# Expert choice of a two-layer tower computed by batch inside the sparse attention, instead of in a stage after it

## What was changed

The routing of a batch moves into the steps of the attention. All engines' steps are now written out (no loop). In step b, TensorE turns and multiplies the routed rows of batch b - 2, ScalarE copies them, and VectorE picks; GpSimd makes the scales of the second norm for one batch at a time with first_scales (22 short operations in a chain, shared with an earlier stage), where before a VectorE and ScalarE helper (moments) made all 32 at once. VectorE writes the normalised rows straight to YA, where before GpSimd copied them there.

```diff
-def sparse_attention(nc, g):
+def sparse_attention(nc, g, YA, chosen, router_wT, router_b):
...
-            with pool.Fori(0, B) as b:
+            def bias(b):
                 pool.wait_ge(normed, b * TB + TB)
...
+            def scales(b):
+                pool.wait_ge(counted, b * TB + TB)
+                first_scales(nc, pool, norm_chain, g, b, 1, 1, ln)
+                pool.sem_inc(r_scaled, 1)
+
+            for b in range(3):
+                bias(b)
+            for b in range(B):
+                scales(b)
+                if b + 3 < B:
+                    bias(b + 3)
...
         def in_steps(eng, step):
-            step(0, 0, True, False)
-            with eng.Fori(0, B // 2 - 1) as n:
-                step(n * 2 + 1, 1, True, True)
-                step(n * 2 + 2, 0, True, True)
-            step(B - 1, 1, False, True)
+            for b in range(B):
+                step(b, b % 2, b + 1 < B, b > 0)
...
         # (TensorE's block)
+            def turn_routed(b):
+                pe.wait_ge(r_normed, b * TB + TB)
+                pe.wait_ge(added, b * TB + TB + 2)
+                for e in range(EC):
+                    for t in range(TB):
+                        last = nc.tensor.transpose(g.PS[:, 6 + e, t * P:(t + 1) * P], YA[:, b * TB + t, e * P:(e + 1) * P],
+                                                   g.identf[:])
+                    last.then_inc(r_turned, 1)
+
+            def logits(b):
+                if b == 0:
+                    pe.wait_ge(w_in, 32)
+                pe.wait_ge(r_copied, b * EC + EC)
+                for t in range(TB):
+                    for e in range(EC):
+                        last = nc.tensor.matmul(g.PS[:, 6, t * EXPERTS:(t + 1) * EXPERTS], rT[:, e, t * P:(t + 1) * P], rw[:, e],
+                                                start=(e == 0), stop=(e == EC - 1))
+                last.then_inc(l_done, 1)
+
             def projected(b):
                 pe.wait_ge(av_ready, b * EC + 3 * EC)
+                if b:
+                    pe.wait_ge(l_read, b)
...
             def step(b, half, ahead, behind):
                 turn_probs(b, 0)
                 scores(b, half, 2)
+                if b > 1:
+                    turn_routed(b - 2)
                 turn_probs(b, 1)
                 scores(b, half, 3)
+                if b > 1:
+                    logits(b - 2)
                 if ahead:
                     turn(b + 1, 1 - half)
                     queries(b + 1, 1 - half)
...
             in_steps(pe, step)
+            turn_routed(B - 2)
+            logits(B - 2)
             projected(B - 1)
+            turn_routed(B - 1)
+            logits(B - 1)
...
         # (ScalarE's block)
+            def copy_routed(b):
+                if b:
+                    act.wait_ge(l_done, b)
+                for e in range(EC):
+                    act.wait_ge(r_turned, b * EC + e + 1)
+                    nc.scalar.activation(rT[:, e], g.PS[:, 6 + e, :], ACT.Copy).then_inc(r_copied, 1)
...
                 exponentials(b, 2)
+                if b > 1:
+                    copy_routed(b - 2)
                 if ahead:
                     copy_y(b + 1, 1 - half)
                 exponentials(b, 3)
...
             in_steps(act, step)
+            copy_routed(B - 2)
+            copy_routed(B - 1)
...
         # (VectorE's block)
+            def routed(b):
+                dve.wait_ge(r_scaled, b + 1)
+                for t in range(TB):
+                    at = b * TB + t
+                    normalise(nc, g, YA[:, at, 0:E], at).then_inc(r_normed, 1)
+
+            def pick(b):
...
+                dve.wait_ge(l_done, b + 1)
+                nc.vector.tensor_tensor(logit[:], g.PS[:, 6, 0:TB * EXPERTS].rearrange("p (t x) -> p t x", t=TB),
+                                        rb[:].unsqueeze(1).broadcast_to(full), ALU.add).then_inc(l_read, 1)
...
+                # reduce max; is_ge; mult; reduce max; is_equal -> chosen: as before, on 128 x 128 in place of 128 x 1024
...
                 for t in range(2, TB):
                     largest(b, half, t, st)
+                if b > 1:
+                    pick(b - 2)
                 if behind:
                     add(b - 1)
...
                 if ahead:
                     for t in range(2):
                         largest(b + 1, 1 - half, t, st)
+                if behind:
+                    routed(b - 1)
 
             in_steps(dve, step)
+            pick(B - 2)
             add(B - 1)
+            routed(B - 1)
+            pick(B - 1)
...
-def choose_experts(nc, g, YA, chosen, router_wT, router_b):
...
```

More of the change, by code:

```diff
@@ L1905, in sparse_attention @@
         waited = sem("waited")
+        rw, rb = sb("rw", [P, EC, EXPERTS]), sb("rb", [P, EXPERTS])
+        number, left_over = sb("number", [P, EXPERTS], I32), sb("left_over", [P, EXPERTS])
+        rT, logit, best, first = sb("rT", [P, EC, S]), sb("logit", [P, TB, EXPERTS]), sb("best", [P, TB]), sb("first", [P, TB])
+        ln = sb("ln", [P, 5, 1, TB])
+        w_in, numbered, counted, r_scaled, r_normed, r_turned, r_copied, l_done, l_read, ln_chain, picked = (sem(n) for n in (
+            "w_in", "numbered", "counted", "r_scaled", "r_normed", "r_turned", "r_copied", "l_done", "l_read", "ln_chain", "picked"))
         block = c.enter_context(nc.Block())
@@ L1914, in _ @@
                                             base=0, pattern=[[-1, P]], channel_multiplier=1))
-            with pool.Fori(0, B) as b:
+            nc.gpsimd.iota(number[:], pattern=[[-1, EXPERTS]], base=EXPERTS, channel_multiplier=0).then_inc(numbered, 1)
+            norm_chain = Chain(pool, ln_chain)
+            def bias(b):
                 pool.wait_ge(normed, b * TB + TB)
-                h = g.H[:, bass.ds(b * TB, TB), :]
+                h = g.H[:, b * TB:(b + 1) * TB, :]
                 nc.gpsimd.tensor_tensor(h, h, g.bo_fold[:].unsqueeze(1).broadcast_to([P, TB, E]), ALU.add).then_inc(biased, 1)
-        def in_steps(eng, step):
-            step(0, 0, True, False)
-            with eng.Fori(0, B // 2 - 1) as n:
-                step(n * 2 + 1, 1, True, True)
-                step(n * 2 + 2, 0, True, True)
-            step(B - 1, 1, False, True)
+            def scales(b):
[8 more added lines that the diff above has]
+                    bias(b + 3)
+        @block.sync
+        def _(sp):
+            sp.dma_start(rw[:], router_wT.rearrange("(c p) x -> p c x", p=P)).then_inc(w_in, 16)
+            sp.dma_start(rb[:], row(router_b)).then_inc(w_in, 16)
+            sp.wait_ge(w_in, 32)
+        def in_steps(eng, step):
+            for b in range(B):
+                step(b, b % 2, b + 1 < B, b > 0)
         @block.tensor
@@ L2102, in add @@
                         dve.wait_ge(added, at + 2)
-                        statistics(nc, g, at - 1)
+                        nc.vector.bn_stats(g.stats[:, at - 1, :], g.H[:, at - 1, :]).then_inc(counted, 1)
                 dve.wait_ge(added, b * TB + TB + 2)
-                statistics(nc, g, b * TB + TB - 1)
+                nc.vector.bn_stats(g.stats[:, b * TB + TB - 1, :], g.H[:, b * TB + TB - 1, :]).then_inc(counted, 1)
+            def routed(b):
[4 more added lines that the diff above has]
+            def pick(b):
+                if b == 0:
+                    dve.wait_ge(w_in, 32)
+                    dve.wait_ge(numbered, 1)
+                    picks.link(nc.vector.tensor_copy(left_over[:], number[:]))
+                full = [P, TB, EXPERTS]
+                dve.wait_ge(l_done, b + 1)
+                nc.vector.tensor_tensor(logit[:], g.PS[:, 6, 0:TB * EXPERTS].rearrange("p (t x) -> p t x", t=TB),
+                                        rb[:].unsqueeze(1).broadcast_to(full), ALU.add).then_inc(l_read, 1)
+                dve.wait_ge(l_read, b + 1)
+                picks.link(nc.vector.tensor_reduce(best[:], logit[:], AX, ALU.max))
+                picks.link(nc.vector.tensor_tensor(logit[:], logit[:], best[:].unsqueeze(2).broadcast_to(full), ALU.is_ge))
+                picks.link(nc.vector.tensor_tensor(logit[:], logit[:], left_over[:].unsqueeze(1).broadcast_to(full), ALU.mult))
+                picks.link(nc.vector.tensor_reduce(first[:], logit[:], AX, ALU.max))
+                picks.link(nc.vector.tensor_tensor(chosen[:, :, b * TB:(b + 1) * TB].rearrange("p x t -> p t x"), logit[:],
+                                                   first[:].unsqueeze(2).broadcast_to(full), ALU.is_equal))
+            picks = Steps(dve, picked)
             norms(0, 0, first=True)
@@ L2513, in routed_experts @@
         slots, tile_expert, b1s = sb("slots", [P, T], I32), sb("tile_expert", [1, SLOT_TILES], I32), sb("b1s", [EH, SLOT_TILES])
-        choose_experts(nc, g, YA, chosen, router_wT, router_b)
+        sparse_attention(nc, g, YA, chosen, router_wT, router_b)
         slots_by_expert(nc, g, chosen, slots, tile_expert, b1s, b1)
@@ L2588, in tower @@
         g.free_sems()
-        sparse_attention(nc, g)
```

## What the kernel has to compute

```python
h = h + attention_1(layernorm(h))        # q, k, v; causal; top 8 of each row; softmax; @ Wo + bo
y = layernorm(h)
logits = y @ router_w.T + router_b       # (4096, 32)
routed_idx = argmax(logits, axis=-1)     # the first of the largest
h = h + expert_mlp[routed_idx](y)        # relu(relu(y @ w1 + b1) @ w2 + b2)
```

## The kernel as it stood

| | us |
|---|---|
| median of 3 runs | 1840.06 |
| lowest and highest run | 1835.37 to 1845.27 |
| the profiled execution, its own time | 1836.04 |
| its span | 1834.3 |
| VectorE busy in the span | 1332.7 (73%) |
| TensorE busy in the span | 1198.3 (65%) |
| ScalarE busy in the span | 694.9 (38%) |
| GpSimd busy in the span | 570.1 (31%) |
| mean granted clock of TensorE, share of full | 0.757 |

### Its profile

The page is one execution under the profiler, slowest core; times in us unless marked ns, Lnnn a source line. Parts: engine busy times, 40 slices in busy tenths (PEclk is TensorE's granted clock), DMA queues, the critical chain, the costliest instruction groups (busy, mean ns, idle before and its releaser), DMA issues. The chain is left out here.

```text
span 1834.3 us, 27852 instructions
## 1 busy us (share of the span) xinstructions
PE 1198.3 (65%) x7341; PEld 672.1 (37%) x7384; DVE 1332.7 (73%) x2257; ACT 694.9 (38%) x1691; POOL 570.1 (31%) x824
## 2 busy tenths in 40 slices
PE   0005565577776899956888885688868887812860
PEld 0003444122222233323555552355534554702750
DVE  4798999688888899979899974677656666451542
ACT  0012332599999000012666676344323332200220
POOL 5351221622332000022566675344321000124006
PEclk9998777555555555569999998799988899555995
DMA  3444000111110111122222210500000000014975
GB/s 69 46 72 61 23 28 29 40 34 34 34 34 18 55 46 40 46 88 55 60 60 63 59 51 13 184 1 1 1 0 1 0 0 1 2 55 130 310 245 175
DMA packets 98378, 103.78 MB, mean 57 GB/s; under 512 B 13144, under 2 KB 94296, under 8 KB 98304
## 3 DMA queue, kind: packets, MB, share of 16 engines
q1 hardware_dynamic: 76240, 73.38, 14.7%
q0 software_dynamic: 4656, 12.72, 3.2%
q10 hardware_dynamic: 17408, 16.78, 2.8%
HBM read 68.10 MB, written 34.73 MB: 56 GB/s over the span
## 5 line engine op out<-in xcount | busy, mean ns | idle before, releaser
L887 DVE TENSOR_REDUCE neg_max<-PS 128x256 f32 (+3 forms) x512 | 385.8, 811 | 36.9 <-PE PS L808 34.8
L1333 DVE TENSOR_REDUCE m_q_max<-PS 128x4 f32<-128x512 f32 (+2 forms) x192 | 194.6, 1042 | 28.2 <-PE PS L1059 23.6
L920 ACT ACTIVATE PS<-PS,neg_max 128x384 f32<-128x384 f32 (+2 forms) x384 | 213.2, 559 | 3.2 <-DVE neg_max L887 0.6
L1304 ACT ACTIVATE m_probs<-PS 128x512 int8<-128x512 f32 (+1 forms) x352 | 175.1, 568 | 80.3 <-PE PS L1059 80.1
L1194 POOL CAST m_steps<-m_probs 128x2048 bf16<-128x2048 int8 (+3 forms) x128 | 165.8, 1324 | 117.3 <-ACT m_probs L1304 114.4
L804 PE MATMUL PS<-sa_qk 32*128 32x384 bf16 (+3 forms) x512 | 114.3, 443 | 71.7 <-ACT PS L920 63.1
L1052 PE MATMUL PS<-mq_other,mq_own 128*128 128x256 bf16 (+3 forms) x505 | 103.4, 308 | 51.0 <-DVE m_q_max L1333 39.6
L804 PE MATMUL PS<-sb_qk 32*128 32x256 bf16 (+3 forms) x512 | 114.5, 443 | 8.7 <-DMA sb_qk<-KT 6.1
L932 POOL TENSOR_TENSOR sa_narrow<-sa_narrow 128x256 f32<-128x256 f32 (+2 forms) x192 | 69.3, 361 | 149.6 <-ACT sa_narrow L914 120.2
L1052 PE MATMUL PS<-mk_other,mk_own 128*128 128x256 bf16 (+3 forms) x485 | 108.4, 298 | 10.7 <-ACT m_probs L1304 5.1
L808 PE MATMUL PS<-mask_k,ident 128*128 128x128 bf16 x512 | 100.8, 300 | 0.0
(11 more groups left out here) (437 smaller groups left out, 2666.2 us busy)
## 6 DMA issues: line engine op xcount, KB each, us to landing
e_w<-in_L_ffn_weights SPq DMA_DIRECT2D x64, 192.0 KB, 3.8
YS<-f_zero SPq DMA_DIRECT2D x16, 512.0 KB, 6.7
e_y<-YS ACTq DMA_DIRECT2D x32, 256.0 KB, 4.8
RS<-e_res ACTq DMA_DIRECT2D x32, 256.0 KB, 4.0
sa_qk<-QT SPq DMA_DIRECT2D x32, 128.0 KB, 2.1
sa_qk<-KT SPq DMA_DIRECT2D x32, 128.0 KB, 2.1
sb_qk<-QT SPq DMA_DIRECT2D x32, 128.0 KB, 2.0
sb_qk<-KT SPq DMA_DIRECT2D x32, 128.0 KB, 2.1
```

The source lines that it names most:

```text
L887: nc.vector.tensor_reduce(out[:, t, bass.ds(b * HG + hg, 1), h:h + 2].rearrange("p g h -> p (g h)"), g.PS[:, 2 * (u % SETS):2 * (u % SETS) ...
L920: last = nc.scalar.activation(bank, bank, ACT.Exp, bias=at(out), accum_out=at(sums))
L1304: nc.scalar.activation(key_tile(probs, h, t)[:, heads[0]:heads[-1] + 1], g.PS[:, WEIGHED + at % 3, 0:len(heads) * w].rearrange("p (n c) -> ...
L1333: v.tensor_reduce(out=q_max[:, half, t, hg * HG + heads[0]:hg * HG + heads[-1] + 1], in_=banks.rearrange("p b (n c) -> p b n c", c=w) if p ...
```

## A guess before measuring

The attention's chain of waits across engines was taken to bound each step, no engine being full. Added 34.5 + 4.6 + 8.5 + 17 less 60.3 removed gave +4 us, plus 1 for the clock: 1845 us, range 1820 to 1868.

## Timing with the edit

New time over old: 1.0075, so slower.

The changed kernel takes 1856.89 us (median of 12 runs, 1850.15 to 1866.9); the kernel before, run beside it, 1841.44 us (12 runs, 1835.37 to 1853.48). The ratio is 1.0075, with a 95% interval from 1.0048 to 1.0102: the change costs about 14 us by the ratio, and the two medians lie 15.5 us apart.

What follows compares the result with a forecast made beforehand.

Steps and rivals of the forecast that it cites:

- the line behind the exponential: Each attention step: routed copies, logits and next batch's turning run serially behind block 2's exponential, about 4.0 us a step.
- the wait for the scales: Each attention step: GpSimd's scales (6.6 us) and the routed norms delay the next batch's norms, 2.9 us a step.
- the tail: Behind the last addition: scales 6.6, norms 1.4, turning 2.0, copy 0.8, logits 3.5, picking 2.6 us, 17 in all.
- The stage taken away: The separate routing stage after the attention, from 1558.3 to 1618.6, is removed: 60.3 us saved.
- the clock's further cost: TensorE idles longer in each attention step, so its clock may fall a little: 1 us.
- Five steps at 6.9 us: Five attention steps each pay 6.9 us for the serial line and the scales, 34.5 us in all.
- The last step and the wait before the last projection: End of attention: the last step pays 4.6 us; routing work of the last batch but one adds 8.5 before the projection.
- the picking: In the attention steps: the small picking operations fit into VectorE's idle time.
- The strongest way to the other side: Attention steps: logits and turning at half cost, GpSimd faster on four columns; a step pays 4 us, time 1820 us.

## Review

### Why the prediction was right, and which of its terms were mis-sized

The main cause of the 14 us lost: the change took a routing stage of 60 us off the end, and paid about 11 us more than that back in steps and tail, because the routed work was put into the attention's own chain of waits and not into the engines' idle time. Each middle step grew from 23.8 to 32.3 us. Two separate prices make nearly all of it, 5.9 and 2.2 us in the step that was read: ScalarE's routed copies stood behind an exponential, and TensorE's logits and its turning of the next batch stood behind the copies; and VectorE waited for norm scales made in a chain of 22 small operations on GpSimd. Moving the copies ahead of the exponential took the kernel from 1.0075 to 0.9917 of the time before; leaving the scales out (so that other rows are routed) took it to 0.9923; both together to 0.9752. In the traces the stretch of attention and routing fell by 30.4, 26.7 and 57.3 us.

- The forecast was 1845 us, 1820 to 1868, most likely within half a per cent of before. Measured: 1856.89, 0.75% slower. The mechanism held: the line behind the exponential, the wait for the scales and the tail were all named, each with a price. The sum was +4 us for the attention and the routing (and 1 for the clock), and the traces show +11.3. That the change would be slower by over half a per cent had a chance of 0.37, hardly less than the 0.38 of the likeliest outcome.
- The stage taken away, 60.3 us, with a tail of 17 us in its place: a saving of 43.3 us forecast, 44.4 measured. The tail's parts held: scales 5.9 (6.6 forecast), turning 1.97 (2.0), logits 3.6 (3.5).
- The line inside each step (copies, logits and turning behind the exponential), forecast at 4.0 us, was 6.1, the term that was mis-sized. The logits were put at 2.2 us, nearer to full clock; they took 3.62 until their modelled end, 3.43 until the turning, and the turning 1.95 instead of 1.04. TensorE had idled 4.82 us before them, and its granted clock was 0.50 over both. In the last step, where only 0.23 us of idle stood before them, the same logits took 1.97 us at a granted clock of 1.00; with the copies ahead of the exponential they took 1.87. The forecast put the clock's further cost at 1 us in all; the line alone came out 2.1 us longer than forecast in the step that was read, and in two of the four middle steps the low clock cost some 1.2 us more, in queries of 6.24 and 6.45 us where the other two had 5.25 and 5.36.
- The Trainium skill, "TensorE: Matmul & The Clock Gate", section "Part 1: The HAM clock gate", says that "the default state is throttled, and activity releases the throttle". By that rule work placed right behind an idle stretch pays the lower clock; the trace agrees for the logits and the turning, with 0.50 granted over them. Not every such stretch did it: the queries of an early step (at 1406.12) stood behind 3.83 us of idle and ran at 1.00, in 3.70 us.
- The wait for the scales, forecast at 2.9 us a step, was 2.2: GpSimd's chain took 5.9 us (1479.66 to 1485.53) where 6.6 had been read from a chain on eight columns, and that is the whole difference.
- Five steps at 6.9 us, 34.5 in all, were forecast; five took 41.4 (four of 8.5, one of 7.6). The last step and the wait before the last projection: 13.1 forecast, 14.3 measured. 41.4 + 14.3 - 44.4 is the +11.3 of the traces; forecast was 34.5 + 13.1 - 43.3.
- That the picking fits VectorE's idle time held: in the step that was read its last operation ended at 1472.86, and VectorE then stood 3.00 us for the projection.
- The strongest way to the other side, logits and scales at half their price and 1820 us, did not come: the logits cost more, not less. Nor does its sum give that time: a step that pays 4 us in place of 6.9 takes 14.5 us off in five steps, and that is about 1830, unless the tail shrinks by 10 us as well. But 1823 us is what the kernel took once the logits stood in idle time.
- Not seen at all: writing the steps out instead of looping them, which the change also did, is itself worth 15 to 23 us in the kernel before (0.9875 and 0.9917 of its time in two sets of runs). So the move of the routing alone costs more than the 14 us of the result: about 29 to 37 us by those ratios, 16 to 18 by the traces of attention and routing (277.0 us against 258.9 and 261.3), with a step of 32.3 us against 22.9 and 23.2. That the measured time lay inside the range is in part luck: without this gain, if it adds in full, it would have been about 1872 to 1880 us, above the 1868 of the range; by the 4.4 to 6.7 us that the traces show it would have been 1861 to 1864, inside it. Why the total gains more than the traces show is open.

### What to carry to other kernels

Moving a stage into the steps of another pays only if each piece stands where its own engine would idle and its input is already there: ask for every inserted instruction what stands ahead of it in its engine's program order, and what waits behind it. In the changed kernel the input of the copies was ready 5.1 us before the exponential they stood behind started (turned at 1488.14, the exponential at 1493.28), and one moved call was worth 29 us, two times the loss. Price matrix work placed behind an idle stretch at the lower clock, and give a chain of small operations on a slow engine a step more of lead before someone waits for it (that last was not tried; only leaving the chain out was). And where a change does two things, as here moving the routing and writing out the loop, time each alone: one hid part of what the other cost.

### What the runs showed of the hardware

- The low clock moves to other work and does not vanish. With 4.8 to 4.9 us of idle TensorE before them the logits of the middle steps took 3.59 to 3.62 us; with about 4.3 (the scales left out) 2.64 to 3.62; within TensorE's idle time, right behind the scores, 1.87 to 1.93. With the logits there only 2.2 us of idle stood before the queries, and yet these took 5.13 to 6.77 us, the longest at a granted clock of 0.54, against 5.25 to 6.51 in the changed kernel; with the scales left out as well they took 3.70 to 5.40. The idle time just ahead does not set the clock alone: in the tail the logits had only 0.69 us of it and took 3.62 us, with 8.52 us ahead of the turning before them.
- One VectorE operation runs beside GpSimd's large addition of the bias (2.36 us in the kernel before, 2.45 after) and is stretched to its length: it took 2.57 and 2.56 us where its three neighbours of the same shape took 0.41 or 0.42. Whether GpSimd is slowed too, no run shows. The Trainium skill, "Advanced Engine Details and Errata", section "VectorE Performance Modes", says that the second VectorE port to SBUF is shared with GpSimd; the trace agrees for this pair, with the 2.57 us against 0.41. The 22 small operations of the scales did not stretch VectorE's work by a comparable amount (a maximum of 128x256 took 0.43 us beside them and 0.43 before).
- The last operation of the picking, whose output is bf16 and stepped across the tile, is dear: 0.71 us for 128x128, where its neighbours took 0.29, and 4.60 us for 128x1024 in the kernel before, where its neighbours took 1.22. Whether the type or the step costs it was not tried.
- The loop over the expert tiles, unchanged code, took 91.5 to 99.2 us from its first to its last hidden layer in the six traces that route the same rows; a single pair of profiles cannot tell a change of some us there from chance.
